# A transformer block in one program: shared experts start in the attention's tail, and routed tokens are gathered by a table

**Profiler page.** One profiled execution on the slowest core, in us unless ns is written; L12 is line 12 of the kernel. 1 busy time (PEld: TensorE's weight loads), 2 busy tenths in 40 slices (PEclk: granted clock), 3 DMA queues, 4 the chain that ended last, 5 costly groups with the idle time before them and its releaser, 6 DMA issues.

```text
span 1136.9 us, 32417 instructions
## 1 busy us (share of the span) xinstructions
PE 1041.9 (92%) x10824; PEld 959.3 (84%) x10825; DVE 777.0 (68%) x1833; ACT 634.2 (56%) x1638; POOL 518.2 (46%) x1186
## 2 busy tenths in 40 slices
PE   5997889999999999628999999999999999999995
PEld 5886577777777777518999999999999999999995
DVE  5995698898888898475454454446676677576653
ACT  4664678888788888425343343335354455355432
POOL 5663268788787888752332233232213223122101
PEclk9998899999999999859999999999999999999998
DMA  6998996676666767803411111111414432342110
GB/s 188 315 315 294 347 329 198 195 210 192 191 196 198 206 194 228 261 26 146 157 46 46 46 56 37 46 56 39 149 57 155 151 133 82 145 140 73 44 52 28
DMA packets 153314, 169.51 MB, mean 149 GB/s; under 512 B 9632, under 2 KB 142752, under 8 KB 153248
## 3 DMA queue, kind: packets, MB, share of 16 engines
q1 hardware_dynamic: 141728, 129.83, 37.6%
q0 software_dynamic: 11520, 38.84, 9.2%
HBM read 113.56 MB, written 55.08 MB: 148 GB/s over the span
## 4 chain that ended last, share of the span: by engine, by line
PE 52%; DVE 1%; DMA 1%; issue 0%; POOL 0%; ACT 0%; POOLq 0%; DVEq 0%
PE gu_ps L485 11%; PE gu_ps L483 11%; PE gu_ps L484 11%; PE y_ps L1404 6%; PE y_ps L1405 6%; PE y_ps L1406 6%; PE e_h_ps L1376 1%; DMA w_raw<-in_W 1%; DVE w_lo L1333 1%; DVE a_lo L1320 0%; POOL out_dram L1239 0%; POOL w_raw L1135 0%; DVE a L1326 0%; ACT w_hi L1304 0%; DVE gated_y L1355 0%
## 5 line engine op out<-in xcount | busy, mean ns | idle before, releaser
L483 PE MATMUL gu_ps<-e_h_hi,w_lo 128*128 128x256 f32 x1152 | 320.2, 278 | 4.9 <-DVE a L1326 3.0
L485 PE MATMUL gu_ps<-e_h_hi,w_hi 128*128 128x256 f32 x1152 | 319.4, 277 | 0.0
L484 PE MATMUL gu_ps<-e_h_lo,w_hi 128*128 128x256 f32 x1152 | 319.2, 277 | 0.0
L115 POOL TENSOR_TENSOR scrap<-scrap 128x1 f32<-128x1 f32 x339 | 71.5, 212 | 512.8 <-DVE x_rows L1362 354.2
L1296 ACT ACTIVATE gelu<-gu_ps 128x256 f32<-128x256 f32 x288 | 110.0, 382 | 323.4 <-PE gu_ps L485 323.4
L483 PEld LDWEIGHTS gu_ps<-e_h_hi,w_lo 128*128 128x128 f32 x1152 | 216.8, 188 | 6.2 <-DVE a L1326 3.2
L1326 DVE TENSOR_TENSOR a<-gelu,gu_ps 128x256 f32<-128x256 f32 x288 | 120.7, 419 | 146.2 <-ACT gelu L1296 144.8
L484 PEld LDWEIGHTS gu_ps<-e_h_lo,w_hi 128*128 128x128 f32 x1152 | 217.0, 188 | 0.0
L485 PEld LDWEIGHTS gu_ps<-e_h_hi,w_hi 128*128 128x128 f32 x1152 | 216.9, 188 | 0.0
L1404 PE MATMUL y_ps<-w_hi,a_lo 128*128 128x256 f32 x576 | 162.8, 283 | 0.5 <-DVE a_lo L1320 0.5
L1405 PE MATMUL y_ps<-w_lo,a_hi 128*128 128x256 f32 x576 | 159.4, 277 | 0.0
(11 more groups left out here) (204 smaller groups left out, 2663.8 us busy)
## 6 DMA issues: line engine op xcount, KB each, us to landing
k_stack<-qk_scratch SPq DMA_DIRECT2D x128, 256.0 KB, 3.7
w_raw<-in_W POOLq DMA_DIRECT2D x24, 1024.0 KB, 7.4
qk_scratch<-qk_hilo SPq DMA_DIRECT2D x16, 1024.0 KB, 4.7
q_stack<-qk_scratch SPq DMA_DIRECT2D x128, 128.0 KB, 3.5
v_win<-v_scratch SPq DMA_DIRECT2D x32, 400.0 KB, 5.0
x_sorted_scratch<-zeros SPq DMA_DIRECT2D x2, 3225.0 KB, 15.8
v_scratch<-v_rows SPq DMA_DIRECT2D x16, 400.0 KB, 2.9
h_sorted_scratch<-zeros SPq DMA_DIRECT2D x2, 3200.0 KB, 13.7
```

The source lines that it names most:

```text
L483: nc.tensor.matmul(out, l_lo, r_hi, start=(i == 0), stop=False)
L484: nc.tensor.matmul(out, l_hi, r_lo, start=False, stop=False)
L485: last = nc.tensor.matmul(out, l_hi, r_hi, start=False, stop=(i == n - 1))
```

**Timings so far.**

- time, median of 3 runs: 1140.75 us (1138.88 to 1142.68)
- the profiled execution: its time, its span: 1138.68 us, 1136.9 us
- busy: PE, DVE, ACT, POOL: 92%, 68%, 56%, 46% of the span
- PE's longest waits: for the reciprocal sums in attention; at the block of the experts, for PE's own sequencer: 19.3 us in 31 waits; 16.4 us in one
- PE busy in slices 17, 18 and 19 of 40 (28.4 us each): 60%, 20%, 80% of the slice
- landing of one of three weight loads of an expert (1024 KB), median: 7.4 us
- landing of a scatter to the output, median: 2.5 us

**Task.**

```python
h = _layernorm(x, axis=-1) * (1 + ca) + sa
x = x + ga * _L0_attn_ref(h, L0_attn_Wq, L0_attn_Wk, L0_attn_Wv, L0_attn_Wo)   # sliding window of 128 keys, 16 heads
h = _layernorm(x, axis=-1) * (1 + cb) + sb
x = x + gb * _L0_ffn_ref(h, ...)
# _L0_ffn_ref: xf is 4096 tokens of 256 features, the inner width is 1024
shared = geglu(xf, w1s, w2s, w3s)          # gelu(x @ w1) * (x @ w2) @ w3
logits = xf @ Wg
idx = jnp.argmax(logits, axis=-1)          # one of 8 experts for each token
for e in range(N_EXPERTS):
    y = geglu(xf, W1[e], W2[e], W3[e])
    final = final + jnp.where((idx == e)[:, None], y, 0.0)
return (shared + final).reshape(B, T, C)
```

**Modification.** There is one block with one program for each engine. All attention steps are unrolled, and the gate and up products of the shared tiles begin at the step after the last attention quad, one slice of 128 inner columns at a time, with the down product two steps behind. Keys and values of a chunk are loaded once and kept in a ring of four for the next chunk. The choice of experts, the ranks and the bounds are worked out on PE and DVE inside the first shared tiles; GpSimd scatters the token numbers into a table, which is read back and transposed into `ids`. Shared results are stored in `x_mid` in the tokens' own order. In the routed tiles, GpSimd gathers the rows of `h_rows` and of `x_mid` by `ids` and scatters the results. The functions `scalar` and `vector` of the tiles are cut from the diff below, as are the routing's DVE steps, the memory layout and the setup.

```diff
-LOOPED = ((3, 15), (19, 28))
+FIRST_TILE = QUADS * CHUNKS
+LAST_STEP = FIRST_TILE + KF * STEPS + 3
+SPLIT_AT = tuple(range(FIRST_TILE - 8, FIRST_TILE + 4))
+SPLIT_NEXT = tuple(range(FIRST_TILE + 4 * KF, FIRST_TILE + 5 * KF))
+ROUTE_AT = QUADS * (CHUNKS + 3)
+IDS_AFTER = 7
+IDS_AT = FIRST_TILE + IDS_AFTER * KF
+ROUTED = ((0, CHUNKS),)
+TURN = 4
+KRING = 4
+FIRST_LOADS = {STEPS - 3: (0,), STEPS - 1: (1, 2)}
...
     for part in range(4):
         rows = slice(part, P, 4)
         q = dram["qk"][part // 2, 0:D, ds(c * P + P, P)].rearrange("(h x) t -> x h t", x=2 * HD)
-        k = dram["qk"][part % 2, D:2 * D, ds(c * P, 2 * P)].rearrange("(h x) t -> x h t", x=2 * HD)
+        k = dram["qk"][part % 2, D:2 * D, ds(c * P + P, P)].rearrange("(h x) t -> x h t", x=2 * HD)
         sp.dma_start(g.q_stack[rows, r].bitcast(F32), q).then_inc(g.qk_in[r], 16)
-        sp.dma_start(g.k_stack[rows, r].bitcast(F32), k).then_inc(g.qk_in[r], 16)
-def load_values(sp, g, dram, c, r):
-    sp.dma_start(g.v_win[:, r], dram["v"][ds(c * P, 2 * P), :].rearrange("(w p) n -> p w n", p=P)
-                 ).then_inc(g.v_in[r], 16)
+        sp.dma_start(g.k_stack[rows, :, c % KRING].bitcast(F32), k).then_inc(g.qk_in[r], 16)
+def load_values(sp, g, dram, c):
+    sp.dma_start(g.v_win[:, c % KRING], dram["v"][ds(c * P + P, P), :]).then_inc(g.v_in[c % KRING], 16)
...
+        sp.wait_ge(s["logits_used"], CHUNKS)
+        for i in range(2, STEPS + 1):
+            if i < STEPS:
+                if i == 2:
+                    for r in range(RING):
+                        sp.wait_ge(h_out[r], 16 * ((CHUNKS - 1 - r) // RING + 1))
+                at_least(sp, s["tile_h_transposed"], i - 2)
+                sp.dma_start(g.rows[:], dram["h_rows"][i * TILE:(i + 1) * TILE, :].rearrange("(s p) d -> p s d", p=P)
+                             ).then_inc(rows_of_tile, 16)
+            if i == 2:
+                sp.wait_ge(s["pv_done"], QUADS_ALL)
+                load_weights(sp, g.raw_next, *(dram[n][0] for n in ("W1", "W2", "W3")), g.next_in)
+            if i == IDS_AFTER:
+                sp.wait_ge(s["scattered_all"], 1)
+                sp.dma_start(listed[:], dram["table"].rearrange("(a p n) o -> p a (n o)", p=P, n=P)
+                             ).then_inc(s["listed_in"], 16)
+            store_shared(sp, i - 2)
+        store_shared(sp, STEPS - 1)
+        sp.wait_ge(s["x_mid_out"], 16 * STEPS)
+        sp.sem_inc(g.x_mid_ready, 1)
...
+        def scatter_tokens(c):
+            nc.gpsimd.indirect_dma_start(
+                out=dram["table"][:, :], out_offset=bass.IndirectOffsetOnAxis(ap=g.slots[:, c:c + 1], axis=0),
+                in_=g.number[:, c:c + 1], in_offset=None).then_inc(s["scattered"], 16)
...
+        pool.wait_ge(s["slots_ready"], 1)
+        for c in range(CHUNKS):
+            scatter_tokens(c)
+        pool.wait_ge(s["scattered"], 16 * CHUNKS)
+        pool.sem_inc(s["scattered_all"], 1)
...
+        def gate_and_up(i, j):
+            if j == 0:
+                pe.wait_ge(s["h_parts_ready"], SUB * (i + 1))
+            if i == 0:
+                pe.wait_ge(s["lo_split"], j + 1)
+            if i == 0 and j == 0:
+                pe.wait_ge(s["exp_done"], QUADS_ALL)
+            at_least(pe, s["mul_done"], KF * i + j - 3)
+            cols = slice(j * P, (j + 1) * P)
+            for which in range(2):
+                products(nc, gu_ps[:, j % 4, which * TILE:(which + 1) * TILE],
+                         [(*weights(g, 0, which, kd, cols, F), g.s_h_hi[:, i % 2, kd], g.s_h_lo[:, i % 2, kd])
+                          for kd in range(KD)], s["gu_done"] if which else None)
+        def down(i, kk):
+            if kk == 0:
+                if i == 0:
+                    pe.wait_ge(s["even_lo_done"], QUADS_ALL // 2)
+                    pe.wait_ge(s["odd_lo_done"], QUADS_ALL // 2)
+                at_least(pe, s["y_used"], i)
+            if i == 0:
+                pe.wait_ge(s["lo_split"], KF + kk // 2 + 1)
+            pe.wait_ge(s["a_ready"], KF * i + kk + 1)
+            w_hi, w_lo = weights(g, 0, 2, kk, slice(0, D), D)
+            for b in range(SUB):
+                cols = slice(b * P, (b + 1) * P)
+                out = pt_ps[:, b, 0:D]
+                nc.tensor.matmul(out, g.a_lo[:, kk, cols], w_hi, start=(kk == 0), stop=False)
+                nc.tensor.matmul(out, g.a_hi[:, kk, cols], w_lo, start=False, stop=False)
+                ins = nc.tensor.matmul(out, g.a_hi[:, kk, cols], w_hi, start=False,
+                                       stop=(kk == KF - 1))
+            ins.then_inc(s["y_step"], 1)
...
+        def turn_tile(i):
+            if i < STEPS:
+                pe.wait_ge(rows_of_tile, 16 * (i - 1))
             else:
-                pe.wait_ge(s["rows_used"], p)
-            for k in range(KD):
-                ins = nc.tensor.matmul(rows_ps[:], g.cond_wide[:, k, b, :],
-                                       g.wmod[:, k, 2 * D + half * 512:2 * D + (half + 1) * 512],
-                                       start=(k == 0), stop=(k == KD - 1))
-            ins.then_inc(s["rows_done"], 1)
+                pe.wait_ge(g.e["rows_in"], SUB * 16)
+            at_least(pe, s["h_parts_ready"], SUB * i)
+            if i == 2:
+                pe.wait_ge(s["o_used"], 2 * CHUNKS)
+            for kd in range(KD):
+                for b in range(SUB):
+                    ins = nc.tensor.transpose(h_ps[:, kd, b * P:(b + 1) * P], g.rows[:, b, kd * P:(kd + 1) * P],
+                                              g.ident[:])
+            ins.then_inc(s["tile_h_transposed"] if i < STEPS else g.e["h_transposed"], 1)
...
+            if live(k + 3):
+                scores(k + 3)
+            if i is not None:
+                gate_and_up(i, j)
+            if j == TURN and i:
+                turn_tile(i + 1)
+            if f >= 2 and f - 2 < KF * STEPS:
+                down(*divmod(f - 2, KF))
...
-                    load_rows(sp, g, dram, "h_sorted" if routed or last else "h_rows", at)
...
-                def body(i, slot, nxt, routed, last):
-                    if not routed and not last:
-                        scatter_h(i + 1)
-                    if not (isinstance(i, int) and i == 0):
-                        pool.wait_ge(s["x_rows_free"], i)
-                    pool.wait_ge(s["x_ready"], i + 1)
-                    apart_on_pool(nc, g, 5)
-                    where = x_rows[:, :, D] if routed else g.slots[:, ds(i * SUB, SUB)]
-                    nc.gpsimd.tensor_copy(index_x[:], where).then_inc(s["index_x_ready"], 1)
-                    pool.wait_ge(s["index_x_ready"], i + 1)
-                    apart_on_pool(nc, g, 6)
-                    if routed:
-                        scatter("out", index_x, x_rows[:, :, 0:D], "x_rows_out")
-                    else:
-                        scatter("x_sorted", index_x, x_rows, "x_rows_out")
-                    pool.wait_ge(s["x_rows_out"], SUB * 16 * (i + 1))
-                    apart_on_pool(nc, g, 7).then_inc(s["x_rows_free"], 1)
-                    if nxt is not None and (not isinstance(nxt, int) or nxt + 1 < E):
-                        pool.wait_ge(s["lo_split"], nxt + 1)
-                        apart_on_pool(nc, g, 4)
-                        load_next_weights(pool, nxt + 1)
...
+        with eng.Fori(0, E // 2 - 1) as k:
+            for u in range(2):
+                expert(2 * k + u, (u + 1) % 2, True)
+        for e in (E - 2, E - 1):
+            expert(e, (e + 1) % 2, e < E - 1)
...
+        def gather(name, which, out, done):
+            for c in range(SUB):
+                nc.gpsimd.indirect_dma_start(
+                    out=out[:, c, :], out_offset=None, in_=dram[name][:, :],
+                    in_offset=bass.IndirectOffsetOnAxis(ap=which[:, c:c + 1].bitcast(U32), axis=0)
+                ).then_inc(s[done], 16)
...
+        def body(i, slot, nxt, e, first):
+            at = pool.snap(pool.to_reg(e * (T // P) + (i - first) * SUB))
+            pool.wait_ge(s["h_transposed"], i)
+            apart_on_pool(nc, g, 9)
+            nc.gpsimd.tensor_copy(index_h[:], g.ids[:, ds(at, SUB)]).then_inc(s["index_h_ready"], 1)
+            pool.wait_ge(s["index_h_ready"], i)
+            apart_on_pool(nc, g, 10)
+            gather("h_rows", index_h, rows, "rows_in")
+            pool.wait_ge(s["x_ready"], i)
+            apart_on_pool(nc, g, 11)
+            scatter()
+            pool.wait_ge(s["x_rows_out"], SUB * 16 * i)
+            apart_on_pool(nc, g, 12)
+            nc.gpsimd.tensor_copy(index_x[:], index_h[:]).then_inc(s["index_x_ready"], 1)
+            pool.wait_ge(s["index_x_ready"], i)
+            apart_on_pool(nc, g, 13)
+            pool.wait_ge(g.x_mid_ready, 1)
+            apart_on_pool(nc, g, 14)
+            gather("x_mid", index_x, x_rows, "x_in")
+            if nxt is not None and (not isinstance(nxt, int) or nxt + 1 < E):
+                pool.wait_ge(s["lo_split"], nxt + 1)
+                apart_on_pool(nc, g, 15)
```

(261 more changed lines are left out.)

1168 lines of the change are left out of this document (536 added, 632 removed).

**Forecast.** The prediction took PE to bound the tiles. From 1141 us it took 55 gained and added 42 and 78 of waits for rows and 6 of half clock: 1212 us, range 1165 to 1250.

**After the run.** Run time went up by 16.3%.

The changed kernel takes 1322.46 us (median of 4 runs, 1321.8 to 1335.49) against 1139.82 us: 1.1625 times as long, with a 95% interval of 1.155 to 1.17. Its profiled span is 1320.2 us, 183.3 us more than before.

What follows compares the result with a forecast made beforehand.

Steps and rivals of the forecast that it cites:

- this path: Routed tiles: GpSimd issues the next rows' gather only after finishing the tile before, so PE waits; 42 us plus 78 us.
- the gain: Between attention and shared tiles: with no barrier, shared tiles fill PE's idle time; 55 us gained, some 5 from traffic and clock.
- 3 us on each of 14 tiles: Routed tiles: rows land after about 14 us, PE wants them at 10.9 us; 42 us of waiting in all.
- 13 us on six first tiles: First tile of six experts: GpSimd's gather stands behind the next weights, so PE waits 13 us six times, 78 us.
- rows would come 24 us into the tile: First tiles of six experts: split wait to 14 us, weights issued in 2.45 us, then 7.4 us until 3 MB land.
- VectorE's split: First tiles of six experts: last piece of the next weights' split ends 2.6 us before the tile's end, 14 us in.
- 7.4: First tiles of six experts: the 3 MB of weights ahead of the row gather take 7.4 us to land.
- The clock: 6 us forecast: Routed tiles: half clock of PE after such pauses adds about 6 us.
- 1086 us for rows that arrive before PE asks: Routed tiles: gathers overlap more than read, nothing is given back, time is 1086 us; faster had chance 0.13.

**Why the direction was right and the size was wrong.**

**The main cause.** The change makes GpSimd gather the rows of the next routed tile, in its order behind the scatter of the last result, the gather of the shared results (`x_mid`) and, in the first tile of six experts, the wait for the split of the next weights and the issue of their 3 MB. PE waits 138.1 us for these rows in 20 tiles. With the gather issued ahead of the last result's scatter and the weights issued by SyncE, the same bytes by the same kind of transfer, the waits fell to 2.0 us and the routed tiles from 522.6 to 355.9 us; the kernel took 1158.13 instead of 1322.46 us. The prediction had this path; what failed were the sizes in its sum, the gain above all, and a cost that it left out.

**The waits: foreseen.** The prediction put 3 us on each of 14 tiles, 42 us in all; they were 43.7 us. It put 13 us on six first tiles, 78 us, because rows would come 24 us into the tile; they were 94.4 us. In one of these tiles, from 866.9 us of the changed kernel, PE got the rows 27.2 us in and had wanted them from 11.7 us on. GpSimd's last wait there is for VectorE's split, which ended some 0.9 us later than in the sum; a short step before the weights' issue added 0.6 us, and the rows came 9.2 us after the weights' issue instead of 7.4.

**The clock: 6 us forecast, 30.6 us measured.** The prediction counted half clock only after the six long pauses, at 1 us each. After a pause of 15.5 us that ended at 894.1 us, PE ran at a granted clock of 0.50, the lower of its two levels (1.2 and 2.4 GHz), until 899.9 us: 23 matmuls at 0.21 instead of 0.12 us, 2.3 us more. The six long pauses were followed by 1.6 to 2.3 us of this each. After seven of the fourteen short pauses it came too, for 9 to 11 matmuls, 1.0 to 1.2 us; a pause of 2.66 us had it and one of 4.09 us had not. That makes about 20 us, with transposes that last 1.12 instead of 0.66 us some 6 more. Measured as a whole, the same 2960 matmuls took 382.7 us with the pauses and 352.1 us without. The Trainium skill (TensorE: Matmul & The Clock Gate, What's actually happening) says that "the default state is throttled, and activity releases the throttle"; the trace agrees, with a granted clock of 0.50 right after this pause and 1.00 from 899.9 us on.

**The scatters of token numbers: not in the sum.** GpSimd writes the table in 32 scatters of single numbers over 40 us, and the prediction has no term for them. With one scatter in place of 32 the shared tiles were 25.6 us shorter. PE does not wait for the table there: while the scatters run, ScalarE stands still, and PE waits for ScalarE.

**The gain: 55 us forecast, 17 us real.** This is the term that was mis-sized most. The prediction took the idle time between attention and the tiles as saved and put no term for the tiles themselves getting longer. They do begin 46.1 us earlier. But PE of the kernel before was busy for 16.0 us of this time already, as its window shows (start:end, length, busy time of PE with its instructions, then the other engines, granted clock, DMA share, GB/s):
```profile
464.00:510.10 46.10, 15.99 (x149) 11.17 (x149) 27.04 (x61) 13.13 (x19) 28.18 (x63) 0.63 0.34 111
```
With the late rows and the scatters both out of the way, the shared tiles take 296.0 us instead of 275.1 and the routed tiles 353.1 instead of 341.6, 32.4 us more in all. Of these about 10 us are 82 more matmuls that now run in the shared stage. About 18 us are slower matmuls at a granted clock of 1.00: the same 2960 of the routed tiles keep PE busy 350.7 us against 339.6, and those of the shared tiles take 0.118 us each against 0.115. The rest is idle time. So work that had stood in the gap was moved, not removed, but the larger part of the lengthening is the slower matmuls, whose cause is open. The kernel took 1121.88 us against 1138.74, a gain of 17 us, with most of the table unwritten.

**The sum.** 38 us less gain, 25 us more half clock, 26 us of scatters and 18 us of longer waits make 107 of the 110 us by which 1212 us missed 1322.46. The prediction gave 1086 us for rows that arrive before PE asks. That did not come by itself; where the two alterations above brought it about, the kernel took 1158.13 us, since the scatters and the slower matmuls remained.

**What to carry to other kernels.**

When a load moves from an idle queue to an engine that works in order, write down everything that stands ahead of it there, waits on other engines included, and compare its landing with the moment at which the consumer asks. Mend all that stands ahead at once: one tile of lag for the results saved 62.7 us here, the weights issued from SyncE 54.7, and both together 164.3. Count a pause of PE with the half-speed matmuls behind it, and do not count an idle stretch as saved before asking what of its work will run inside the stage that fills it, and whether that stage keeps its own time. Scatters of single numbers held up an engine here that waits for none of them: look at what stands still beside them.

**What was not expected of the hardware.**

While the 32 scatters of 128 numbers ran, ACT stood still for 25 us with its inputs ready, and the profile names only "remote" as the releaser, which is no instruction. Other transfers were slowed beside them. The transfer view from 511 to 552 us, queue and kind: packets, MB, share of 16 engines; first the changed kernel, then the same with one scatter:
```profile
q1 hardware_dynamic: 544, 0.52, 54.9%
q1 hardware_dynamic: 1088, 1.05, 8.0%
```
This is the queue of SyncE's loads and stores: 54.9% of 16 engines over 41 us is 0.66 us for one packet, against 0.05 us with one scatter. A packet of instructions was slow too, in the changed kernel from 547 to 553 us:
```profile
q8 instruction: 1, 0.02, 12.5%
```
12.5% of 16 engines over 6 us is 12.0 us for one packet. But it is counted where it starts, after 547 us, when ACT was at work again (546.82), so it is not what held ACT. What did stays open.

GpSimd slows beside DVE's splits: an operation on one column took 1.67 us beside them and 0.19 us in other tiles. The Trainium skill (SBUF — State Buffer, Who interferes with whom) says that "A DVE instruction with two SBUF inputs contends with a GpSimd instruction that reads SBUF", SBUF being the on-chip memory. DVE's split subtracts two tiles there and GpSimd's operation reads one; the rows agree in kind, and no run here measured this alone.

Matmuls of one form started 0.113 us apart in some stretches and 0.118 us in others at a granted clock of 1.00. In the kernel before it was 0.1135 us at 600 us and 0.1177 us at 800 us; in the changed kernel it was about 0.118 us at full clock in both stages. With all waits and 31 scatters gone the routed stage still ran its 2960 matmuls in 350.7 us against 339.6 us before; the reason is open.
